# Inverse roots of the layer norms: GpSimd (add, power) in place of ScalarE (root) and VectorE (reciprocal)

**Profiler page.** One profiled execution on the slowest core, in us unless ns is written; L12 is line 12 of the kernel. 1 busy time (PEld: TensorE's weight loads), 2 busy tenths in 40 slices (PEclk: granted clock), 3 DMA queues, 4 the chain that ended last, 5 costly groups with the idle time before them and its releaser, 6 DMA issues.

```text
span 326.0 us, 6228 instructions; the slowest of 8 cores (321.2 to 326.0 us)
## 1 busy us (share of the span) xinstructions
PE 267.3 (82%) x2388; PEld 206.2 (63%) x2388; DVE 208.8 (64%) x495; ACT 139.5 (43%) x300; POOL 76.1 (23%) x117
## 2 busy tenths in 40 slices
PE   7496799779998799878846958689978989996594
PEld 7375698569976698657635746445544545553594
DVE  2659788867898678997908973079995630001265
ACT  2375036634347432354101235414434567784251
POOL 1054503636025350244410040200011110000160
PEclk9899699979999799999995976959997999997599
DMA  7960000207288659200110459858200000000000
GB/s 115 297 197 6 1 2 1 64 0 181 51 110 114 105 146 107 40 0 3 30 44 0 97 141 121 146 104 110 30 2 2 3 3 2 2 2 3 0 3 32
DMA packets 22874, 19.71 MB, mean 60 GB/s; under 512 B 6076, under 2 KB 22204, under 8 KB 22844
## 3 DMA queue, kind: packets, MB, share of 16 engines
q1 hardware_dynamic: 22844, 19.31, 31.7%
HBM read 13.38 MB, written 3.80 MB: 53 GB/s over the span
## 4 chain that ended last, share of the span: by engine, by line
PE 46%; DVE 25%; DMA 9%; issue 7%; SPq 5%; ACT 4%; POOL 3%; DVEq 0%; ACTq 0%; POOLq 0%
PE ps L1025 13%; PE ps L1089 9%; PE ps L1192 8%; PE ps L1177 6%; DMA Q<-mrow 5%; PE ps L1149 5%; SPq L544 4%; DVE hT L848 4%; DVE ps L853 4%; DVE xn L834 3%; DMA raw_u<-in_up_w 2%; PE ps L1173 2%; POOL sq L636 2%; DVE stat L918 1%; DVE xT L841 1%
## 5 line engine op out<-in xcount | busy, mean ns | idle before, releaser
L636 POOL TENSOR_TENSOR sq<-relu 128x512 f32<-128x512 f32 (+1 forms) x40 | 42.4, 1064 | 131.6 <-ACT relu L717 111.9
L769 ACT ACTIVATE pr<-ps 128x512 f32<-128x512 f32 (+3 forms) x96 | 47.0, 494 | 41.4 <-PE ps L1177 39.0
L1025 PE MATMUL ps<-xT,wall 128*128 128x512 f32 (+1 forms) x240 | 58.8, 401 | 5.8 <-DVE xT L841 3.4
L1089 PE MATMUL ps<-wall,hT 128*128 128x256 f32 x384 | 56.0, 298 | 5.0 <-DVE hT L848 5.0
L1089 PEld LDWEIGHTS ps<-wall,hT 128*128 128x128 f32 x384 | 51.0, 199 | 6.3 <-DVE hT L848 5.9
L1025 PEld LDWEIGHTS ps<-xT,wall 128*128 128x128 f32 x240 | 44.6, 207 | 15.1 <-issue 3.6
L853 DVE CUSTOM_DVE_ANT_0 ps<-ps,mask 128x512 f32<-128x512 f32 (+1 forms) x48 | 41.1, 880 | 5.7 <-PE ps L1149 5.7
L848 DVE TENSOR_TENSOR hT<-sq,hT 128x512 fp32r<-128x512 f32 x32 | 32.5, 1025 | 9.3 <-POOL sq L636 5.3
L1192 PE MATMUL ps<-pr,V 128*17 128x128 f32 (+6 forms) x768 | 35.0, 257 | 2.3 <-ACT sums L780 2.3
L1177 PE MATMUL ps<-Q,K 128*128 128x128 bf16 (+6 forms) x384 | 34.3, 211 | 2.1 <-DMA Q<-mrow 2.1
L717 ACT ACTIVATE relu<-ps 128x512 f32<-128x512 f32 (+1 forms) x40 | 22.2, 557 | 23.8 <-PE ps L1025 19.1
(11 more groups left out here) (98 smaller groups left out, 368.6 us busy)
## 6 DMA issues: line engine op xcount, KB each, us to landing
k_parts_d<-parts SPq DMA_DIRECT2D x8, 384.0 KB, 5.0
K<-k_parts_d SPq DMA_DIRECT2D x8, 384.0 KB
K<-ones SPq DMA_DIRECT2D x4, 512.0 KB, 6.0
K<-k_parts_d SPq DMA_DIRECT2D x8, 256.0 KB
raw_u<-in_up_w SPq DMA_DIRECT2D x2, 512.0 KB, 8.4
raw_d<-in_down_w SPq DMA_DIRECT2D x1, 1024.0 KB, 11.2
x<-in_x SPq DMA_DIRECT2D x2, 512.0 KB, 11.6
K<-k_parts_d SPq DMA_DIRECT2D x8, 128.0 KB
```

The lines of the kernel that those rows point to most:

```text
L636: nc.gpsimd.tensor_tensor(sq[:, u % 2, 0:width(c)], r, r, ALU.mult).then_inc(sq_done, 1)
L769: nc.scalar.activation(pr[:, e % NPR, :, q0:P], ps[:, bank_of(event), :].rearrange("p (j q) -> p j q", j=G)[:, :, q0:P], ACT.Exp, scale=SC ...
L1025: mm = nc.tensor.matmul(dst, lhs(a, k), rhs(b, k), start=(n == 0), stop=(n == 3 * len(chunks) - 1))
L1089: mm = nc.tensor.matmul(ps[:, 4 + Y_RING[ring] % 2, 0:D], hid[a][:, i, P * j:P * j + P], wd[b][:, i, :], start=(i == 0 and m == 0), stop=( ...
```

**Starting point.**

- time, median of 3: 326.78 us
- profiled execution, its own time: 327.75 us
- span of the profile (slowest core): 326.0 us
- PE busy: 267.3 us, 82%
- DVE busy: 208.8 us, 64%
- ACT busy: 139.5 us, 43%
- POOL busy: 76.1 us, 23%
- chain that ended last: PE 46%, DVE 25%, DMA 9%, issue 7%, SPq 5%, ACT 4%, POOL 3%

**Computes.**

```python
def ln(x):  return (x - mean(x)) / sqrt(var(x) + 1e-5)
def ffn(h):
    route = top_k(h @ gate_w, 2).sum()
    y = square(relu(h @ up_w)) @ down_w + (h @ expert_w) * route
    return (y - mean(y)) * rsqrt(var(y) + 1e-5) * gamma + beta
x = x + 0.5 * ffn(ln(x))
x = x + causal_attention_16_heads(ln(x))
x = x + 0.5 * ffn(ln(x))
```

**Change tried.** The standard deviation (ScalarE, Sqrt) and its reciprocal (VectorE) become an addition of epsilon and a power of -0.5 on GpSimd, linked by a semaphore, at the places of the events root and root2 in the list. VectorE waits for rs instead of sd. ScalarE's two dummy activations that load the tables ahead (preexp, preroot) go, and its first one loads Exp instead of Sqrt.

```diff
-    add(("preexp",))
...
-    add(("preroot",))
...
+            link(nc.gpsimd.memset(power[:], -0.5))
...
+                elif kind == "root":
+                    part, c = what
+                    n = tiles_of(c) if part == "a" else TC
+                    gp.wait_ge(mv_ready, LN[(part, c)] + 1)
+                    link(nc.gpsimd.tensor_scalar(rs[:, 0:n], mv[:, 0:n, 1], EPS, None, ALU.add))
+                    nc.gpsimd.tensor_tensor(rs[:, 0:n], rs[:, 0:n], power[:, 0:n], ALU.pow).then_inc(rs_ready, 1)
+                elif kind == "root2":
+                    v = what[0]
+                    gp.wait_ge(mv2_ready, v + 1)
+                    r = rs2[:, v % 2:v % 2 + 1]
+                    link(nc.gpsimd.tensor_scalar(r, mv2[:, v % 2, 1:2], EPS, None, ALU.add))
+                    nc.gpsimd.tensor_tensor(r, r, power[:, 0:1], ALU.pow).then_inc(rs2_ready, 1)
...
-            def root(ln, n):
-                act.wait_ge(mv_ready, ln + 1)
-                nc.scalar.activation(sd[:, 0:n], mv[:, 0:n, 1], ACT.Sqrt, bias=eps_t[:, 0:1]).then_inc(sd_ready, 1)
...
-            nc.scalar.activation(scratch[:], eps_t[:], ACT.Sqrt).then_inc(act_own, 1)
+            nc.scalar.activation(scratch[:], eps_t[:], ACT.Exp).then_inc(act_own, 1)
...
-                elif kind == "root2":
-                    v = what[0]
-                    act.wait_ge(mv2_ready, v + 1)
-                    nc.scalar.activation(sd2[:, v % 2:v % 2 + 1], mv2[:, v % 2, 1:2], ACT.Sqrt, bias=eps_t[:, 0:1]).then_inc(sd2_ready, 1)
...
-                v_.wait_ge(sd_ready, ln + 1)
+                v_.wait_ge(rs_ready, ln + 1)
...
-                link(nc.vector.reciprocal(rs[:, 0:n], sd[:, 0:n]))
...
-                    v_.wait_ge(sd2_ready, v + 1)
-                    link(nc.vector.reciprocal(rs2[:, k:k + 1], sd2[:, k:k + 1]))
+                    v_.wait_ge(rs2_ready, v + 1)
```

More of the change, by code:

```diff
@@ L326, in build @@
         mv = tiny("mv", [P, TC, 2])
-        sd = tiny("sd", [P, TC])
         rs = tiny("rs", [P, TC])
@@ L330, in build @@
         mv2 = tiny("mv2", [P, 2, 2])
-        sd2 = tiny("sd2", [P, 2])
+        power = tiny("power", [P, TC])
         rs2 = tiny("rs2", [P, 2])
@@ L403, in build @@
         dve, pool = sem("dve"), sem("pool")
-        stats_done, mv_ready, sd_ready, xn_ready = (sem(n) for n in ("stats_done", "mv_ready", "sd_ready", "xn_ready"))
+        stats_done, mv_ready, rs_ready, xn_ready = (sem(n) for n in ("stats_done", "mv_ready", "rs_ready", "xn_ready"))
         turned, xT_hi, xT_lo = (sem(n) for n in ("turned", "xT_hi", "xT_lo"))
@@ L410, in build @@
             sem(n) for n in ("moe_done", "y_done", "route_ready", "moe_scaled", "y_summed"))
-        mv2_ready, sd2_ready, yh_ready, x_beta, x_done = (sem(n) for n in ("mv2_ready", "sd2_ready", "yh_ready", "x_beta", "x_done"))
+        mv2_ready, rs2_ready, yh_ready, x_beta, x_done = (sem(n) for n in ("mv2_ready", "rs2_ready", "yh_ready", "x_beta", "x_done"))
         out_stored = sem("out_stored")
@@ L691, in _ @@
                     weight_hi(wp[m][0][:], raw_w[:, m], wp_loaded, 48)
[L692 to L699, removed]
                 elif kind == "turn":
```

**After the run.** New time over old: 1.0345, so slower.

The change took 336.8 us (median of 4 runs, 335.02 to 340.03) against 326.86 us before in the same comparison: 1.0345 of the time, 95% interval [1.0262, 1.0427], so slower by 9.9 us between the medians and by 11 us by the ratio. In some executions of either kernel the cores of one die show a lower granted clock and the time is longer; every ratio is of runs without it, every median is of all runs.

What follows compares the result with a forecast made beforehand. Around the roots the kernel was taken as bound by TensorE with VectorE close behind. The terms -0.6 - 0.4 + 0.4 + 0.2 = -0.4 us gave 326.4 us, range 324.8 to 328.6.

Steps and rivals of the forecast that it cites:

- what a power costs: At exposed roots: a GpSimd power 0.1 to 0.3 us above small operations; +0.4 us in all.
- which roots stand behind other work: Last chunk's root behind a GpSimd subtraction: rows start about 1.3 us later, key copies leave room, +0.2 us.
- The gain from VectorE's reciprocals: Off VectorE, mid-chunk rows and row maxima: six exposed reciprocals, 1.2 us at most, half reaching the end, -0.6 us.
- The gain from ScalarE: Start of the third chunk: TensorE no longer idles 0.55 us for a relu held behind a root, -0.4 us.
- The tail: From last mean to last normalization, 0.63 us before: the very last root changes by about 0 to +0.2 us.
- The strongest rival: GpSimd power not cheap: 1 us more each at six exposed roots, 6 us, 333 us; slower by over 0.5%: 0.25.

**Why the prediction was wrong.**

It forecast 326.4 us (324.8 to 328.6) and no measurable change; the kernel took 336.8 us, 3.45% more than before.

**The main cause.** The nine roots of the chunks on GpSimd make VectorE's rows late and with them TensorE's transposes: VectorE waits 16.3 us for them, where it waited 3.4 us for ScalarE's roots before. With these nine put back on ScalarE and VectorE (and the two dummy activations with them), the kernel took 1.0078 of the time before, where the whole change took 1.0345 and, on another chip, 1.0320. So about three quarters of the loss (2.4 of 3.2%) is theirs. TensorE shows it: up to the transposes of the last chunk it stood idle for 5.7 us more than before (35.2 us in place of 29.5, from 30 us on) and was busy for 1.4 us more, with 4.5 us more at the lower of its two granted clocks.

**The step that failed: what a power costs.** The prediction forecast that a root is ready 0.55 to 0.8 us after its mean, so that each exposed root changes by 0 to +0.2 us. It took a power as 0.1 to 0.3 us above a small GpSimd operation of 0.19 us. It measured 0.57 us for one column and 1.04 us for four, 0.38 and 0.84 us above a multiplication at the same place (0.19 and 0.20 us). A root of a chunk is ready 1.3 us after GpSimd begins on it. With a multiplication in place of the power for the chunk roots alone (the inverse roots left out), the kernel took 1.0146 of the time before, so over half of the loss was gone.

**A second step that failed: which roots stand behind other work.** The prediction saw one, that of the last chunk behind a key subtraction, and gave it 0.2 us, as what follows would wait for the key copies. The three others ahead of the attention stand behind the square of the third up product in GpSimd's list, and their rows had no slack left after the power: 3.4 us from mean to rows at the second boundary. The last one had no such room either: VectorE waited 2.77 us for it, and from the last tile's sum to the chunk's transposes it took 14.6 us in place of 12.1. With these four moved ahead in GpSimd's list, the power kept, the kernel took 1.016 of the time before: half of the loss was gone. A move to another engine's list is a move behind that engine's other work; the sum has to be made at each place, with the length of what stands ahead.

**The gain from VectorE's reciprocals, put at 0.6 us, did not show.** The 4.4 us of reciprocals went, but the norms grew by 5.4 us (both measured on core 3), and VectorE's busy time fell by 2.6 us only. GpSimd adds beta right behind the power, just as the norm starts, and together the norm takes 0.95 us in place of 0.48. GpSimd's addition of epsilon, released together with yh, takes 0.51 us, where one of four columns with GpSimd and VectorE apart takes 0.23 us. The Trainium skill's page "SBUF — State Buffer" (section "SBUF: two separate sides") says that one port pair is shared by VectorE and GpSimd as an exclusive lock, also for a VectorE operation with two SBUF inputs when GpSimd's reads SBUF. The trace agrees: the norm (yh and x) and yh (y and gamma) have two such inputs, the pairs measure 0.95 against 0.48 us and 0.51 against 0.23 us, and in the last tile GpSimd's addition, started beside yh, ends 0.08 us after it (329.87 and 329.79). It was not the main cause: with the beta additions moved ahead of the tile roots, the norm's median was 0.485 us again and VectorE's wait for chunk roots stayed at 16.3 us. But it has a price: the distance of two tiles, 3.53 us before and 3.86 after, was 3.52 us there, 2.2 us less over the first three chunks. That kernel's total (348.5 us) shows no gain: up to the transposes of the last chunk its TensorE was busy for 140.8 us in place of 135.3, with 36.7 us at the lower granted clock in place of 27.3.

**The gain from ScalarE, put at 0.4 us, was taken back.** This gain was to come from a relu that ScalarE no longer holds back behind a root. At the start of the third chunk TensorE's 0.55 us wait for it is gone; but GpSimd's squares now stand behind the tile root, the next relu waits 1.04 us for them, and at the start of the second chunk TensorE has a new wait of 0.55 us for a relu.

**The tail** was put at 0 to +0.2 us for each root. The last mean to the last norm went from 0.63 to 1.31 us, +0.7 us, since the addition of epsilon takes 0.51 us and the power 0.57.

**The strongest rival was named rightly in kind:** a power that is not cheap, with squares queued behind it. It was priced at 1 us more for each and 333 us, with a chance of one in four for slower by over 0.5%. The surcharge was smaller, 0.38 and 0.84 us, and the result higher, 336.8 us, as the place in the list added about as much.

**What stays open:** the last 0.8% (2.6 us) with the chunk roots put back. Its trace places most of it: the tiles of the first three chunks took 36.7 us, 2.1 us more than before, and the time between the chunks only 0.8 us more. How it splits into the waits for the tile roots (7 us) and the collisions with the beta additions wasn't measured as a time. With the tile roots alone put back the tiles took 33.7 us, less than before, but the kernel took 344.7 us (lowest 340.1), no better than with the whole change. Why TensorE ran for longer at its lower clock there too (31.2 us), and what that cost, is open.

**What to carry to other kernels.**

Before an operation goes to an engine that is mostly idle, look up two things at each place: the length of this very operation there (a power is no multiplication), and what stands ahead of it in that engine's list at the moment its input is ready. An engine at 23% busy before, and 32% after, can still be the one that everybody waits for, when its operations sit on the hand-over between two stages. And where one result lets an operation start on VectorE and another on GpSimd, both run side by side; if both work in SBUF, check in the trace that they don't lengthen each other.

**What the runs showed of the hardware.**

- A power on GpSimd with fp32: 0.57 us for 128x1, 0.73 for 128x2, 1.04 for 128x4, where a multiplication takes 0.19 to 0.20 us. Four columns in one instruction cost less than two times one column.
- Side by side, a VectorE norm of 128x256 with two SBUF tensors goes from 0.48 to 0.95 us while GpSimd adds 128x256 (0.73 us), and GpSimd's addition over one column takes 0.51 us beside VectorE's yh (0.48 us).
- ScalarE's root (0.30 us) with VectorE's reciprocal (0.16 us) were 0.46 us of work; GpSimd's addition and power are 1.1 us for one column and 1.3 us for four.
- The same power of 128x4 took 1.33 to 1.55 us where VectorE multiplied two SBUF tensors of 128x512 (0.68 us each) beside it.
- TensorE's granted clock stood at 1.00 or 0.50 of its 2.4 GHz, so 2.4 or 1.2 GHz. After the change, on core 0, TensorE stood idle from 59.87 to 64.27 us for the rows behind the first chunk's root, and from 66 to 69 us, busy all the time, its clock was 0.50.
